# Attention turns of a fused cross-attention and routed FFN kernel: staging order, weight loads spread over the turns, and output copies in two halves

## The diff under test

Three things are done.

1. SyncE's queue no longer waits for the values of group g before it begins to stage group g+2 into the same buffer: it waits for the last scores of group g, issues the first three products (`STAGE_CUT`), then the sums, then the other three products, and then the sums back, the pack and the spread. Before, the two halves of the staging lay behind the sums and behind the pack.
2. The expert weights, issued before in bursts of three, three, two and three, go out at the end of a turn, at most two a turn: W1 of experts 3 and 4, 5 and 6, 7 in turns 0 to 2, and one W2 in each of turns 2 to 4.
3. `take_outputs` copies `o_ps` in two halves. The upper 512 columns go as soon as the first half of the last step's values is done (`pv_upper`, now counted in every group), the lower 512 after the rest. The next group's values wait for `raw_upper` in their first half and for `raw_done` in their second.

```diff
+STAGE_CUT = 3
...
             for g in range(2 * NG - 1):
                 shift_rows((g + 1) % 2, g + 1)
-                sp.wait_ge(pv_done, (g + 1) * NSTEP + 2)
+                if g + 2 < 2 * NG:
+                    sp.wait_ge(st_ready, (g + 1) * NSTEP * GH)
+                    stage(g % 2, (g + 2) // NG, (g + 2) % NG // 2, range(0, STAGE_CUT))
                 sums_away(g)
                 if g + 2 < 2 * NG:
-                    stage(g % 2, (g + 2) // NG, (g + 2) % NG // 2, range(0, NPROD // 2))
+                    stage(g % 2, (g + 2) // NG, (g + 2) % NG // 2, range(STAGE_CUT, NPROD))
                 sums_back(g)
                 pack(g)
-                if g + 2 < 2 * NG:
-                    stage(g % 2, (g + 2) // NG, (g + 2) % NG // 2, range(NPROD // 2, NPROD))
                 spread(g)
-                if g == 0:
-                    first_weights(range(3, 6))
-                elif g == 2:
-                    first_weights(range(6, E))
-                elif g == 4:
-                    second_weights(range(0, E_EARLY))
+                if g < 3:
+                    first_weights(range(3 + 2 * g, min(5 + 2 * g, E)))
+                if 2 <= g < 2 + E_EARLY:
+                    second_weights(range(g - 2, g - 1))
...
                 if n == 0:
-                    act.wait_ge(pv_upper, 1)
+                    act.wait_ge(pv_upper, 2 * NG)
...
                     if g0:
-                        pe.wait_ge(raw_done, g0)
+                        pe.wait_ge(raw_done if half else raw_upper, g0)
...
-                elif g0 == LAST and s == NSTEP - 1:
+                elif s == NSTEP - 1:
                     last.then_inc(pv_upper, 1)
...
             def take_outputs(g0):
 
                 v.wait_ge(biased, TT // 2)
-                v.wait_ge(pv_done, g0 * NSTEP + NSTEP + 2)
+                v.wait_ge(pv_upper, g0 + 1)
                 if g0:
                     v.wait_ge(sums_out, 16 * g0)
                     v.wait_ge(packed, 16 * GH * g0)
-                nc.vector.tensor_copy(raw, o_ps).then_inc(raw_done, 1)
+                nc.vector.tensor_copy(raw[:, 512:], o_ps[:, 512:]).then_inc(raw_upper, 1)
+                v.wait_ge(pv_done, g0 * NSTEP + NSTEP + 2)
+                nc.vector.tensor_copy(raw[:, 0:512], o_ps[:, 0:512]).then_inc(raw_done, 1)
```

More of the change, by code:

```diff
@@ L105 @@
                               key=lambda p: -p[1])) for step in STEPS]
+for _first, _second in (VALUE_PIECES[0], VALUE_PIECES[-1]):
+    assert all(p[1] >= S // 2 for p in _first) and all(p[2] <= S // 2 for p in _second)
 LAST = NB * NG - 1
@@ L296, in xattn_ffn @@
         w2_in = sem("w2_in")
+        raw_upper = sem("raw_upper")
         raw_done = sem("raw_done")
```

## What the kernel has to compute

```python
def xattn(x, mem, Wq, Wkv, Wout, bout):          # x (2,1024,256), mem (2,154,256)
    q = x @ Wq
    k, v = jnp.split(jnp.concatenate((mem, x), axis=1) @ Wkv, 2, axis=-1)
    q, k, v = (to_heads(q), to_heads(k), to_heads(v))      # 16 heads of 16
    dots = jnp.einsum('bhid,bhjd->bhij', q, k) * scale
    dots = jnp.where(j_idx > i_idx + mem_len, -jnp.inf, dots)
    attn = jax.nn.softmax(dots, axis=-1)
    out = jnp.einsum('bhij,bhjd->bhid', attn, v)
    return out.transpose(0, 2, 1, 3).reshape(b, n, dim) @ Wout + bout

def ffn(x, Wg, W1, W2):                          # T = 2048, E = 8, cap = 256
    probs = jax.nn.softmax(xt @ Wg, axis=-1)
    # each expert takes its top 256 tokens; a token goes to its best expert among those
    # that took it, or to its most probable one: tok2exp, weights
    for e in range(E):
        h = gelu(xt @ W1[e]) @ W2[e]             # exact gelu, F = 512
        out = out + where(tok2exp == e, weights, 0)[:, None] * h
    return out

x = x + xattn(layernorm(x), ctx_1024, Wq, Wkv, Wout, bout)
x = x + ffn(layernorm(x), Wg, W1, W2)
```

## Where the time went without the edit

| what | value |
|---|---|
| median of 3 runs | 370.21 us |
| profiled execution, its own time | 370.41 us |
| its span | 368.5 us |
| granted TensorE clock over the span | 0.999 |
| busy PE / ACT / DVE / POOL | 352.1 / 264.9 / 204.4 / 124.6 us |
| exponentials (L890, ACT), 192 of them | 168.0 us busy, 0.2 us idle before them |
| scores (L1141, PE), 1920 matmuls | 100.8 us busy |
| values (L1165, PE), 1024 matmuls | 96.8 us busy |

### Profiler output for the unedited kernel

One profiled execution on the slowest core, in us unless ns is written; L12 is line 12 of the kernel. 1 busy time (PEld: TensorE's weight loads), 2 busy tenths in 40 slices (PEclk: granted clock), 3 DMA queues, 4 the chain that ended last, 5 costly groups with the idle time before them and its releaser, 6 DMA issues.

```text
span 368.5 us, 11138 instructions
## 1 busy us (share of the span) xinstructions
PE 352.1 (96%) x4401; PEld 227.7 (62%) x4401; DVE 204.4 (55%) x700; ACT 264.9 (72%) x386; POOL 124.6 (34%) x220
## 2 busy tenths in 40 slices
PE   8999999999999999999999999998778999999993
PEld 7757547443535344443445444687666899999992
DVE  4999797454545455463536545498778233333231
ACT  2675554999999999999999999515871555454530
POOL 6445669001000313122031303702423455555422
PEclk9999999999999999999999999999999999999999
DMA  8724789500548434661549424600660422222100
GB/s 261 191 90 131 246 242 346 163 18 11 139 122 273 124 112 120 192 156 50 143 122 267 127 44 130 196 1 3 230 230 9 143 87 84 89 92 78 60 26 32
DMA packets 37327, 47.71 MB, mean 129 GB/s; under 512 B 8764, under 2 KB 26610, under 8 KB 37265
## 3 DMA queue, kind: packets, MB, share of 16 engines
q1 hardware_dynamic: 34368, 40.26, 37.2%
q0 software_dynamic: 2560, 6.30, 5.6%
q10 hardware_dynamic: 337, 0.32, 0.3%
HBM read 32.71 MB, written 13.81 MB: 126 GB/s over the span
## 4 chain that ended last, share of the span: by engine, by line
PE 78%; ACT 9%; DVE 7%; issue 2%; POOL 2%; DMA 1%; POOLq 0%
PE ps L1165 20%; PE ps L1141 19%; PE ps L1382 9%; PE ps L1394 9%; PE ps L1119 8%; ACT pbuf L890 7%; PE ps L1065 4%; PE ps L1034 2%; DVE stats L1760 1%; ACT v_st L939 1%; DVE xe L1755 1%; PE ps L1371 1%; DMA mid<-token_rows,slot_tok 1%; PE ps L1258 1%; POOL pbuf L776 1%
## 5 line engine op out<-in xcount | busy, mean ns | idle before, releaser
L890 ACT ACTIVATE pbuf<-ps 128x948 f32<-128x948 f32 (+2 forms) x192 | 168.0, 1019 | 0.2 <-PE ps L1141 0.2
L1726 DVE SCALAR_TENSOR_TENSOR pbuf<-pbuf,seen 128x128 f32<-128x128 f32 (+1 forms) x256 | 69.6, 304 | 63.3 <-ACT pbuf L890 62.8
L1141 PE MATMUL ps<-q_st,k_st 98*32 98x512 bf16 (+4 forms) x1920 | 100.8, 327 | 1.5 <-ACT pbuf L890 1.3
L1165 PE MATMUL ps<-pbuf,v_st 128*32 128x512 f32 (+4 forms) x1024 | 96.8, 473 | 0.0
L1141 PEld LDWEIGHTS ps<-q_st,k_st 98*32 98x32 bf16 x1920 | 49.4, 96 | 66.1 <-issue 26.3
L745 POOL TENSOR_TENSOR mid<-mid 64x256 f32<-64x256 f32 x28 | 20.3, 751 | 69.8 <-DVE pbuf L1719 51.3
L1165 PEld LDWEIGHTS ps<-pbuf,v_st 128*32 128x32 f32 x1024 | 27.3, 109 | 25.4 <-issue 11.8
L1382 PEld LDWEIGHTS ps<-mid,piece_f 128*128 128x128 f32 x320 | 38.7, 192 | 1.2 <-issue 0.3
L1382 PE MATMUL ps<-mid,piece_f 128*128 128x128 f32 x320 | 39.0, 275 | 0.2 <-issue 0.2
L1394 PE MATMUL ps<-pbuf,mid 128*128 128x256 f32 x160 | 37.7, 379 | 0.0
L975 ACT ACTIVATE mid<-ps 128x512 f32<-128x512 f32 x20 | 11.9, 597 | 34.6 <-PE ps L1382 34.5
(11 more groups left out here) (267 smaller groups left out, 385.5 us busy)
## 6 DMA issues: line engine op xcount, KB each, us to landing
wts<-in_L_ffn_W SPq DMA_DIRECT2D x16, 512.0 KB, 5.4
k_st<-k_cut SPq DMA_DIRECT2D x48, 147.2 KB, 3.0
q_st<-q_cut SPq DMA_DIRECT2D x48, 128.0 KB, 2.9
q_cut<-wts SPq DMA_DIRECT2D x8, 384.0 KB, 3.9
k_cut<-wts SPq DMA_DIRECT2D x8, 384.0 KB, 4.3
token_rows<-xe SPq DMA_DIRECT2D x4, 512.0 KB, 4.2
mid<-mid SPq DMA_DIRECT2D x28, 64.0 KB, 2.6
mid<-reciprocals SPq DMA_DIRECT2D x28, 64.0 KB, 2.3
```

The lines of the kernel that those rows point to most:

```text
L890: nc.scalar.activation(pbuf[:, s % 2, r, c0:end], st_ps[(s * GH + r) % NST][:, c0:end], ACT.Exp, scale=SCALE).then_inc(exp_done, 1)
L1141: last = nc.tensor.matmul(st_ps[(s * GH + r) % NST][c:c + 32, a:z], k_st[pa][:, r, t * P + c:t * P + c + 32], q_st[pa][:, r, q0 + a - c0:q ...
L1165: last = nc.tensor.matmul(o_ps[32 * r:32 * r + 32, a:z], v_st[pa][:, t, r, :], pbuf[:, s % 2, GH - 1 if t == SHORT else r, a + dc:z + dc], ...
L1726: last = nc.vector.scalar_tensor_tensor(a, a, 3.0e38, seen[:, off:off + w], ALU.min, ALU.mult)
```

## Timing with the edit

About level: a run takes 0.26% less time than it did.

The kernel after takes 369.55 us (median of 21 runs, 368.91 to 370.39), the kernel before, beside it, 370.41 us (21 runs, 369.69 to 372.69). The ratio is 0.9974, with a 95% interval of 0.9965 to 0.9983: faster by about a quarter of a per cent, 0.6 to 1.3 us. The profiled execution of the kernel after took 369.76 us and its span is 367.9 us.

The account below looks back on a forecast made before the run. The prediction took ScalarE to bound the eight attention turns; at most -0.2 us of idle time and +0.1 us for an added instruction and semaphore came to about 0, giving 370.2 us, within 369.6 to 370.9 us.

Parts of the forecast that it names:

- at most 0.2 us can be gained: Eight attention turns: ScalarE, busy 21.00 of 21.00 us, sets the time; only its idle time, at most 0.2 us, is removable.
- The copy is over some 0.6 us sooner, but that is slack: Group hand-over: an estimated 0.65 us instead of 1.23 behind the last values; no gain, as ScalarE ran on without a gap.
- The staging is issued 5 to 7 us sooner, and the margin already sufficed: SyncE's queue: staging DMAs, ending at 102.24 plus 0.59 us before scores at 105.82, go earlier, only widening a sufficient margin.
- One more VectorE instruction and one more semaphore a turn may cost 0.1 us: In the turns: the added instruction and semaphore cost +0.1 us in the sum, if any of it shows.
- On the slow side: Seven turns: staging or late queue delays copy and values; at 0.3 us a turn, 372.3 us; slower by over 0.3%: 0.10.

## Looking back

### Why the prediction was wrong

The prediction said 370.2 us (369.6 to 370.9) and no change. Measured were 369.55 us and a ratio of 0.9974 (0.9965 to 0.9983): a small gain, clear of the noise. The time lies 0.05 us below the range, and the ratio still within the 0.3% to which the prediction gave a chance of 0.82. That it came so near is due to how small the hidden wait was; the argument for no change was wrong.

The main cause of the gain is the shorter copy behind a group's last values. Before, one copy of 1.23 us ended 0.21 us before the next group's first values could start. These ended late, and the 9th exponential of the turn, which needs their half of the buffer free, started 1.00 us behind the 8th. With the copy in two halves, 0.69 us of it lie behind the last values, and the distance is 0.88 us. Part of that 0.12 us is caught up later in the turn (the 13th exponential starts 0.84 us behind the 12th before and 0.87 after); a turn takes 20.92 us instead of 21.00. Over the seven turns with a copy ahead of them that is 7 x 0.08 = 0.56 us, and the traces show the same: the 192 exponentials took 166.44 us from the first start to the last instead of 167.00. With the split copy alone the ratio was 0.9975 (0.9963 to 0.9987) and a turn took 20.92 us; with the new order of the queue alone it was 0.9993 (0.9981 to 1.0005) and 21.00 us.

Point by point:

- **ScalarE is busy 21.00 of 21.00 us and idle for 0.2 us in all, so at most 0.2 us can be gained.** This step failed. ScalarE does set the pace, but its busy time is no proof that it never waits. An exponential lasts 1.02 us in the profile and the next one starts 0.84 us after it, so a wait of up to about 0.18 us between two of them leaves no idle time. The wait that the change removed was 0.12 us. Made 0.34 us longer by an extra copy, the same wait broke the surface as 0.31 us idle. The 0.2 us of idle time, for its part, lay ahead of the very first exponential and had nothing to do with the turns. The Trainium skill, in "Perfetto Trace Analysis", section "Optimizing Scalar/DVE Operations", says that an operation's data-access overhead, about 93 ns for ScalarE on SBUF and 51 ns on PSUM, shows about twice as long in the profiled latency, as the write-acknowledgement half overlaps with the next instruction. The trace agrees that there is such an overlap; at 0.18 us it is larger than these figures, and the measurement decides.
- **The copy is over some 0.6 us sooner, but that is slack.** The size was right: behind the last values lie 0.69 us instead of 1.23. The slack was not there, and this is the second half of the same failed step: the values started 0.21 us after the copy's end, and that small distance was the sign that one waited for the other. With 256 more columns copied, which moved the copy by 0.34 us, a turn grew by 0.34 us, and the kernel took 373.3 us (ratio 1.0074). In the other direction the path is worth less: of the 0.54 us taken off the copy, 0.11 us reached the values, which then start 0.42 to 0.43 us behind their scores even though the copy is over 0.69 us ahead of them (in all three kernels with the copy in halves).
- **The staging is issued 5 to 7 us sooner, and the margin already sufficed.** It was, and by more: the last staging DMA for the last group is issued at 198.3 instead of 206.5. With the whole copy this moved nothing in the turns, which took 21.00 us with either queue. But the old margin was smaller than the prediction read it, as it counted to the issue and not to the landing. In the profile before, the DMA issued at 102.24 landed at 105.14, 0.7 us before the scores at 105.82, and the last one, issued at 206.48, landed 3.4 us later, 0.9 us before the scores at 210.82. With the copy in halves, one release for both and the old queue, the last group's scores began only 0.3 us behind the last landing, and that turn took 21.01 us instead of 20.92. With the longer copy the last DMA landed at 213.0, and ScalarE waited 0.68 us; with the new queue beside the longer copy this wait was gone (1.0074 became 1.0051, intervals overlapping, but 169.3 us of exponentials instead of 170.2).
- **One more VectorE instruction and one more semaphore a turn may cost 0.1 us.** Nothing of that is seen: a turn with the copy in halves takes no longer than the first turn before, which has no copy at all. The separate release of the upper half brings nothing either, as with one release for both halves a turn still took 20.92 us.
- **On the slow side: staging, now earlier, or a late queue holds up the copy.** It did not happen; each half of the copy started about 0.1 us behind the end of its values.

What stays open: the measured gain is 0.6 to 1.3 us and the turns give 0.56. Where the rest comes from, if it is more than noise, can't be read from one profile of each kernel, as the stretches outside the turns differ by as much between kernels in which nothing there was meant to change. The first exponential starts at 64.53 us before and 64.60 after, but at 63.70 with the new queue alone and at 65.05 with the split copy alone. From the last exponential to the first matmul with an expert's second weights pass 60.39 us before and 60.25 after, and 60.11 to 60.60 in the seven profiles, in no order that follows the edits. From there to the last matmul it is 70.57 us in all seven. For the same reason the span of the profile with the new queue alone, 367.9 us, is no shorter path: its turns are those of the kernel before, and only its start was early.

That the old queue's thin margin costs a little in some executions of the kernel before is possible. It did cost 0.09 us in the one profile told above, with the copy in halves; the profile of the kernel before itself shows none.

### What to carry to other kernels

On an engine that overlaps consecutive instructions, compare the starts and not the busy time: here one pair of equal instructions lay 1.00 us apart where its neighbours lay 0.84 apart, and 0.87 apart in the one turn without the copy, and this was a wait, even at 100% busy. When a consumer starts a constant short time (0.2 us here) behind a producer, take the producer to be on the path until a run with a longer producer says otherwise. A copy that has to wait for the last piece of its input is best cut, so that only the last piece's share lies behind it, and a transfer's margin is counted to its landing. For a gain of a fraction of a per cent, compare the stretch that was changed and not the spans of two profiles.

### What the runs showed of the hardware that was not expected

- Exponentials of 948 columns last 1.02 us in the row but follow each other at 0.84 us; where one had been held back, it is shown with 0.96 us instead. The mean of a group therefore rises when its waits are removed (1019 to 1030 ns over 192) and falls when they are added (1016 ns with the longer copy, at 2.9 us idle).
- From the modelled end of the values to the start of the exponential that they release passed 0.45 to 0.47 us in all seven kernels, and 0.20 to 0.21 us from the end of a copy to the first values where the copy was the last to come.
- A copy of 512 columns out of PSUM on VectorE took 0.69 us, one of 1024 columns 1.23 us, one of 256 columns 0.42 us. The next copy on the same engine started 0.34 us after the last one's start, 0.08 us before its shown end.
- The kernel begins with 60 equal matmuls (128x128, bf16) at 1.36 us. They start 107 ns apart at first and 56 ns apart later; the spacing changes when the record of the full granted clock (2.4 GHz) begins. In seven profiles this was between 4.1 and 7.1 us, so the 60 took 4.79 to 6.21 us, and the first exponential came the later (63.70 to 65.05 us) the later the change. So the turns begin up to 1.35 us apart in otherwise equal stretches, where the change gained 0.56 us in them.
